# Moving split weights out to DRAM and back in 48 paced pieces instead of eight whole transfers

## The chip, the cores and the metric

The kernel runs on one core of one Trainium2 chip. The metric is the device time of one execution in microseconds (us). The times shown for the kernel before are three runs; the profile is one further execution.

## What is computed

A macaron block over 2048 tokens of width 256 (8 sequences of 256): a feed-forward half, an attention part, and the same feed-forward half again, with the same weights both times.

```python
x = L0_attn_hidden_states                        # (8, 256, 256)
x = x + 0.5 * ffn(layernorm(x), gate_w, w1, w2, w3, sw1, sw2, sw3)
x = x + attn(layernorm(x), Wq, Wk, Wv, ...)
x = x + 0.5 * ffn(layernorm(x), gate_w, w1, w2, w3, sw1, sw2, sw3)

# ffn: 8 experts, the top 2 of each token, hidden width 176, plus a shared expert
scores = sigmoid(xt @ gate_w.T)
h = einsum('td,edh->eth', xt, w1); u = einsum('td,edh->eth', xt, w3)
y = einsum('eth,ehd->etd', silu(h) * u, w2)
return einsum('etd,te->td', y, combine) + silu(xt @ sw1) * (xt @ sw3) @ sw2

# attn: q, k, v by a projection, a convolution of 4 taps and silu; then per step and head
S = S * exp(g); delta = (v - k @ S) * beta; S = S + outer(k, delta); o = q @ S
```

## The kernel before

**Split weights.** Every product is computed in three matmuls of a "high" and a "low" part (`acc3`, lines 378 to 380), so each weight is held twice: `w13h` and `w13l` (128 partitions, 9 experts, 352 columns; two halves `k` each, 1584 KB a tile) and `w2h` and `w2l` (88 partitions, 9 experts, 256 columns; two halves each, 792 KB a tile). The ninth expert is the shared one. The eight tiles are made once, ahead of the first feed-forward half. Attention needs their room, so they are written to DRAM (`kept_...`, L1000, issued by ScalarE, "ACTq" in the rows) during the first feed-forward half and read back into other places of SBUF during attention (`bring_back`, L423 to L433, issued by SyncE, "SPq").

**A feed-forward half** runs 62 jobs of 128 rows: 46 tiles of rows sorted by expert and 16 tiles of the shared expert; in the first half the order is 12 shared, 46 sorted, 4 shared. Iteration q of the loop does the up product of job q on TensorE (PE), the transpose of the input of job q+2 (L611), the transpose of the hidden rows of job q-1 (L648) and the down product of job q-2. ScalarE (ACT) follows with silu (L1009), two casts (L1017, L1024) and the copy of the result (L1033). VectorE (DVE) makes the low parts. Sorted rows are loaded by SyncE, `xin<-sorted_x` (L451, 128 KB a tile, a ring of four), and results stored by it, `sorted_y<-ysb` (L457, 128 KB). GpSimd (POOL) scatters the rows before (L1282) and gathers results (L1295). All transfers of a core share 16 DMA engines.

**The eight transfers out** are issued in ScalarE's loop, after the result copy of iterations 20, 23, ..., 41. VectorE waits for their landing at the end of the half.

**Attention's chunk steps.** After projections, convolution and the triangular inverse, eight steps c = 0 to 7 walk along the sequence. PE does in iteration c, in this order: predict(c) (L809), within(c-1) (L815, signals `o_ok`), turn(c-2) (L825, `ot_ok`), deltas(c) (L837, `d_ok`), across (L844), update(c) (L849, `su_ok`), the transposes of the next layernorm (L867), project_out(c-2), across again and the scores. ACT's copy `dlt` (L1173) comes once a step, after deltas. DVE signals `on_ok` when the normalised output of a step is written. These steps hold many small matmuls of 32 x 32. A weight tile may come back only where `qkv` or `silug` has been read, which is what the counts waited for by `bring_back` say.

**Order of the queues.** Each engine runs its instructions in the order written. On SyncE `bring_back` stands between the loads of the inverse and `sorted_tiles(1)`, whose first load waits for GpSimd's scatter. PE waits for all eight tiles (`back13`, `back2`) only at the first up and down product of the second half.

Of the kernel before, what the change touches and what calls it, by code (L numbers as in the profile page):

```python
# [10 lines left out]
F32 = mybir.dt.float32  # L11
# [61 lines left out]
POS1 = 4  # L73
PAIRS = E // 2
LATE = 3
LN2 = 3


# [56 lines left out]
def macaron(nc, x, wq, wk, wv, wg, wa, wb, wo, cwq, cwk, cwv, a_log, dt_bias, nw, gate_w,  # L135
# [184 lines left out]

    Q0, G0 = FA + 4 * NT * VD, FA
    t1 = weights(1, [Q0, Q0 + W13B, Q0 + 2 * W13B, G0], [BR + i * SL for i in range(4)])
    UPS = [-(-(i + 1) * W13B // (4 * NG * FEAT)) for i in range(3)] + [-(-W13B // (4 * NG * VD))]
    DOWNS = -(-W2B // (4 * NG * H * CH))
    xn2 = at("xn2", 16 * KB, [P, NT, D])
    xhi2 = at("xhi2", 32 * KB, [P, KD, NG * P], F32R)
    xlo2 = at("xlo2", 34 * KB, [P, KD, NG * P], F32R)
# [71 lines left out]
    def _(sp):  # L399
# [17 lines left out]
                             w2[:, k * HH:(k + 1) * HH, :].rearrange("e p d -> p e d")).then_inc(s["rw_2"], 16)  # L417

        def bring_back():
            t = ffn[1]  # L420
            ups = [("w13h", 0), ("w13h", 1), ("w13l", 0)]
            sp.wait_ge(s["ot_ok"], NG * UPS[0])
            sp.dma_start(t["w13h"][0][:, :, :].bitcast(F32), kept["w13h"][0]).then_inc(s["back13"], 16)  # L423
            sp.wait_ge(s["on_ok"], UPS[3])
            sp.dma_start(t["w13l"][1][:, :, :].bitcast(F32), kept["w13l"][1]).then_inc(s["back13"], 16)
            sp.wait_ge(s["o_ok"], DOWNS)
            for name in ("w2h", "w2l"):
                for k in range(2):
                    sp.dma_start(t[name][k][:, :, :].bitcast(F32), kept[name][k]).then_inc(s["back2"], 16)
            for i in (1, 2):  # L430
                name, k = ups[i]
                sp.wait_ge(s["ot_ok"], NG * UPS[i])
                sp.dma_start(t[name][k][:, :, :].bitcast(F32), kept[name][k]).then_inc(s["back13"], 16)  # L433

        def clear_sorted(g):
            sp.wait_ge(s["zero_ok"], 1)
# [106 lines left out]
    def _(pe):  # L543
# [49 lines left out]
        def feed_forward(f):  # L593
            t = ffn[f]
            expert = {}

            def turn_in(q):
                kind, i = JOBS[f][q]
                x_ = turned(f, q)
                if kind == "ex":  # L600
                    pe.wait_ge(s[f"xin{i % XR}"], 16 * (used(NX, XR, i % XR) * f + i // XR + 1))
                    rows = t["xin"][:, i % XR, :]
                else:
                    rows = xn2[:, i, :]
                if x_ >= 2:
                    pe.wait_ge(s["xl_ok"], x_ - 1)
                if f == 1 and q < 2:
                    pe.wait_ge(s["l2_lo"], NC)
                    pe.wait_ge(s["l2_sc"], NC)
                for k in range(KD):  # L610
                    mm = pe.transpose(ps[:, 2 + x_ % 2, k * P:(k + 1) * P], rows[:, k * P:(k + 1) * P],  # L611
                                      ident[:, C_ID:C_ID + P])
                mm.then_inc(s["t1_ok"], 1)

            def up(q):
                kind, i = JOBS[f][q]
                if q == 0 and f == 0:
                    pe.wait_ge(s["wlo_sh"], 1)
                if q == 0 and f == 1:
                    pe.wait_ge(s["back13"], 16 * 4)  # L620
                    pe.wait_ge(s["posi_ok"], NG + 1)
                if f == 0 and q == FIRST[0][0]:
                    pe.wait_ge(s["wlo_p"], PAIRS - LATE + 1)
                    pe.wait_ge(s["wlo_v"], LATE - 1)
                if q >= 2:
                    pe.wait_ge(s["a_ok"], NJ * f + q - 1)
                dst = ps[:, q % 2, 0:UP]
                if kind == "sh" and f == 0:
                    pe.wait_ge(s["xlo_ok"], i // 2 + 1)
                    xs = [(xhi[:, k, i * P:(i + 1) * P], xlo[:, k, i * P:(i + 1) * P]) for k in range(KD)]  # L630
                else:
                    x_ = turned(f, q)
                    pe.wait_ge(s["xl_ok"], x_ + 1)
                    xs = [(t["xh"][:, x_ % XS, k, :], t["xl"][:, x_ % XS, k, :]) for k in range(KD)]
                e = E if kind == "sh" else bass.ds(expert[i], 1)
                for k in range(KD):
                    wh, wl = t["w13h"][k][:, e, :], t["w13l"][k][:, e, :]
                    if kind == "ex":
                        wh, wl = wh.rearrange("p o c -> p (o c)"), wl.rearrange("p o c -> p (o c)")
                    mm = acc3(pe, dst, xs[k][0], xs[k][1], wh, wl, k == 0, k == KD - 1)  # L640
                mm.then_inc(s["up_ok"], 1)

            def turn_hidden(q):
                pe.wait_ge(s["a_ok"], NJ * f + q + 1)
                if q >= 2:
                    pe.wait_ge(s["al_ok"], NJ * f + q - 1)
                for k in range(2):
                    mm = pe.transpose(ps[0:HH, 4 + q % 2, k * P:(k + 1) * P], t["a"][:, q % 2, k * HH:(k + 1) * HH],  # L648
                                      ident[:, C_ID:C_ID + P])
                mm.then_inc(s["t2_ok"], 1)  # L650

            def down(q):
                kind, i = JOBS[f][q]
                if q == 0 and f == 0:
                    pe.wait_ge(s["wlo_sh"], 2)
                if q == 0 and f == 1:
                    pe.wait_ge(s["back2"], 16 * 4)
                    pe.wait_ge(s["wo_ev"], NT)
                if f == 0 and q == FIRST[0][0]:
                    pe.wait_ge(s["wlo_v"], LATE + 1)  # L660
                pe.wait_ge(s["al_ok"], NJ * f + q + 1)
                if q >= 2:
                    pe.wait_ge(*evicted(f, q - 2))
                dst = ps[:, 6 + q % 2, 0:D]
                e = E if kind == "sh" else bass.ds(expert[i], 1)
                for k in range(2):
                    wh, wl = t["w2h"][k][:, e, :], t["w2l"][k][:, e, :]
                    if kind == "ex":
                        wh, wl = wh.rearrange("p o c -> p (o c)"), wl.rearrange("p o c -> p (o c)")
                    mm = acc3(pe, dst, t["ah"][:, q % 2, k, :], t["al"][:, q % 2, k, :], wh, wl, k == 0, k == 1)  # L670
                mm.then_inc(s["dn_ok"], 1)

            if f == 1:
                turn_in(0)
                turn_in(1)
            for q in range(NJ + 2):
                if q == POS1:
                    positions(f, 1)
                for g in range(NG):
                    if q == FIRST[f][g] - 1:  # L680
                        pe.wait_ge(s["owner_ok"], NG * f + g + 1)
                        _, regs = nc.values_load_multi_w_load_instructions(
                            t["owner"][0:1, g, 0:GX], engines=[pe.engine], min_val=0, max_val=E - 1,
                            skip_runtime_bounds_check_because="a count of experts, cut off at the last one on VectorE")
                        expert.update({g * GX + j: v for j, v in enumerate(regs)})
                if q < NJ:
                    up(q)
                if q + 2 in TURNED[f]:
                    turn_in(q + 2)
                if 1 <= q <= NJ:  # L690
                    turn_hidden(q - 1)
                if q >= 2:
                    down(q - 2)
# [239 lines left out]
    def _(act):  # L933
# [58 lines left out]
            act.wait_ge(s["rw_2"], 32)  # L992
            act.copy(ffn[0]["w2h"][k][:, 0:E, :], ffn[0]["r2"][k][:, 0:E, :]).then_inc(s["whi_2"], 1)

        def keep(name, k):

            act.wait_ge(s["wlo_sh"], 2)
            act.wait_ge(s["wlo_p"], PAIRS - LATE + 1)
            act.wait_ge(s["wlo_v"], LATE + 1)
            act.dma_start(kept[name][k], ffn[0][name][k][:, :, :].bitcast(F32)).then_inc(s["kept_ok"], 16)  # L1000

        def feed_forward(f):
            t = ffn[f]
# [34 lines left out]
            for q in range(NJ + 2):  # L1038
                if q < NJ:
                    silu(q)  # L1040
                if q + 2 in TURNED[f]:
                    high_in(q + 2)
                if 1 <= q <= NJ:
                    high_hidden(q - 1)
                if q >= 2 and JOBS[f][q - 2][0] == "ex":
                    result(q - 2)
                if f == 0 and q in (0, 1):
                    high_pair(q + 2)
                if f == 0 and q in (2, 3):
                    high_down(q - 2)  # L1050
                for i, (name, k) in enumerate(itertools.product(("w13h", "w13l", "w2h", "w2l"), range(2))):
                    if f == 0 and q == FIRST[0][0] + 8 + 3 * i:
                        keep(name, k)

        def store_results():
            for c in range(NC):
# [355 lines left out]
    def _(v):  # L1412
# [140 lines left out]
        def feed_forward(f):  # L1553
# [77 lines left out]
                    combine(n)  # L1631
            v.wait_ge(s["cmb_ok"], NT * (f + 1))
            if f == 0:
                v.wait_ge(s["kept_ok"], 16 * 8)
                v.sem_inc(s["moe_ok"], 1)

        def convolve():
# [312 lines left out]
```

## Time and profile before

| | us |
|---|---|
| Median of 3 runs | 760.14 (757.71 to 769.13) |
| The profiled execution | 756.58 |
| Its span, first to last instruction | 754.8 |
| First feed-forward half's loop and tail | about 58 to 230 |
| Chunk steps | about 434 to 590 |
| Second feed-forward half's loop | from about 596 |
| DMA traffic of the whole run | 85.01 MB |
| PE / DVE / ACT / POOL busy | 68% / 63% / 38% / 33% |

In the rows a line starts with a time in us from the span's start where the view is one of time. "busy" is what an engine executed; the bracket at the end is its idle time just before and what ended it. "issue" is a wait for which the profile shows no releaser.

### The profile page before, as it was taken

How to read it: one execution, taken by the hardware profiler on the slowest of the kernel's cores; microseconds unless marked ns; L12 is line 12 of the kernel's file. 1: busy time of each engine (PE TensorE's matmuls, PEld its weight loads, DVE VectorE, ACT ScalarE, POOL GpSimd, SP SyncE). 2: the span in 40 equal slices, each digit the busy share in tenths (PEclk: the TensorE clock that was granted, in tenths of full speed). 3: DMA queues.
4: the chain of work that ended last, by engine and by line, in shares of the span. 5: the costliest groups of instructions: out<-in, count | busy, mean ns of one | idle time of the engine just before them, and what ended most of it. 6: DMA issues, size and time to landing. Idle time of an engine off the chain costs nothing.

```text
span 754.8 us, 18518 instructions
## 1 busy us (share of the span) xinstructions
PE 511.6 (68%) x7054; PEld 461.6 (61%) x7054; DVE 474.6 (63%) x984; ACT 288.7 (38%) x716; POOL 248.3 (33%) x231
## 2 busy tenths in 40 slices
PE   2778988679922899574200077877575779999993
PEld 1268977579911798443200066766465569999992
DVE  5888533237656468899799336858367375446665
ACT  4552544335504588930100021223152425555540
POOL 1558500044073100299199900000003543005135
PEclk9879989879965799878755569989895689999996
DMA  9983577476230000002500550023822324437435
GB/s 232 316 317 123 169 257 264 135 205 188 94 90 21 1 1 2 0 2 38 132 0 0 124 46 5 4 89 110 186 87 93 105 67 163 124 118 210 134 91 161
DMA packets 76312, 85.01 MB, mean 113 GB/s; under 512 B 33748, under 2 KB 68996, under 8 KB 74244
## 3 DMA queue, kind: packets, MB, share of 16 engines
q1 hardware_dynamic: 66536, 54.76, 25.8%
q0 software_dynamic: 6144, 16.79, 6.9%
q10 hardware_dynamic: 3548, 12.28, 5.2%
q8 instruction: 60, 0.98, 0.6%
q14 instruction: 24, 0.20, 0.1%
HBM read 42.35 MB, written 41.45 MB: 111 GB/s over the span
## 4 chain that ended last, share of the span: by engine, by line
PE 48%; DVE 18%; POOL 10%; DMA 10%; issue 9%; ACT 4%; SPq 1%; DVEq 0%; POOLq 0%; ACTq 0%
PE ps L378 11%; PE ps L379 10%; PE ps L380 10%; DMA xin<-sorted_x 6%; POOL yg L1295 3%; PE ps L648 3%; PE ps L611 3%; POOL U L1380 3%; POOL tmpP L1374 3%; PE ps L849 2%; PE ps L837 2%; DVE ysum L1641 2%; PE ps L809 2%; DMA yg<-sorted_y,posi 1%; PE ps L815 1%
## 5 line engine op out<-in xcount | busy, mean ns | idle before, releaser
L1282 POOL DMA_INDIRECT sorted_x<-xn,posi x64 | 67.1, 1049 | 181.6 <-DVE posi L1541 163.0
L1295 POOL DMA_INDIRECT yg<-sorted_y,posi x64 | 61.7, 964 | 195.3 <-DMA sorted_y<-ysb 156.9
L1560 DVE TENSOR_TENSOR a<-sil,ps 128x176 f32<-128x176 f32 x124 | 41.7, 336 | 116.5 <-ACT sil L1009 115.2
L378 PE MATMUL ps<-w2h,al 88*128 (+1 forms) x248 | 83.7, 338 | 0.8 <-DVE al L1573 0.8
L1009 ACT ACTIVATE sil<-ps 128x176 f32<-128x176 f32 x124 | 39.4, 318 | 109.6 <-PE ps L380 109.5
L378 PE MATMUL ps<-w13h,xl 128*128 (+1 forms) x216 | 73.6, 341 | 8.2 <-issue 7.6
L380 PE MATMUL ps<-w13h,xh 128*128 (+1 forms) x216 | 72.7, 337 | 0.0
L379 PE MATMUL ps<-w13l,xh 128*128 (+1 forms) x216 | 72.6, 336 | 0.0
L379 PE MATMUL ps<-w2l,ah 88*128 (+1 forms) x248 | 72.4, 292 | 0.0
L380 PE MATMUL ps<-w2h,ah 88*128 (+1 forms) x248 | 72.0, 290 | 0.0
L837 PE MATMUL ps<-R,tt 32*32 32x64 f32 x768 | 15.0, 228 | 73.4 <-DVE R L1789 69.0
L837 PEld LDWEIGHTS ps<-R,tt 32*32 32x32 f32 x768 | 13.1, 113 | 75.0 <-issue 75.0
L648 PE MATMUL ps<-ident,a 128*88 128x128 f32 x248 | 50.5, 287 | 10.7 <-DVE a L1560 10.7
L1566 DVE TENSOR_TENSOR xl<-ps,xh 128x256 fp32r<-128x256 f32 x108 | 45.8, 424 | 16.7 <-ACT xh L1017 15.6
L1573 DVE TENSOR_TENSOR al<-ps,ah 88x256 fp32r<-88x256 f32 x124 | 51.1, 412 | 1.2 <-ACT ah L1024 0.8
L378 PEld LDWEIGHTS ps<-w2h,al 88*128 88x128 f32 x248 | 49.9, 201 | 3.1 <-DVE al L1573 2.8
L1024 ACT CAST ah<-ps 88x256 fp32r<-88x256 f32 x124 | 46.1, 372 | 12.5 <-PE ps L648 12.0
L379 PEld LDWEIGHTS ps<-w2l,ah 88*128 88x128 f32 x248 | 50.0, 202 | 0.0
L380 PEld LDWEIGHTS ps<-w2h,ah 88*128 88x128 f32 x248 | 49.5, 200 | 0.0
L378 PEld LDWEIGHTS ps<-w13h,xl 128*128 128x128 f32 x216 | 43.1, 200 | 9.3 <-issue 9.2
L1033 ACT COPY ysb<-ps 128x256 f32<-128x256 f32 x92 | 34.3, 373 | 30.6 <-PE ps L380 30.3
L611 PE MATMUL ps<-ident,xin 128*128 128x128 f32 x184 | 37.2, 285 | 12.9 <-DMA xin<-sorted_x 12.9
(232 smaller groups left out, 1382.4 us busy)
## 6 DMA issues: line engine op xcount, KB each, us to landing
xin<-sorted_x SPq DMA_DIRECT2D x92, 128.0 KB
sorted_y<-ysb SPq DMA_DIRECT2D x92, 128.0 KB
sorted_x<-zero SPq DMA_DIRECT2D x8, 736.0 KB, 14.2
kept_w13h<-w13h ACTq DMA_DIRECT2D x2, 1584.0 KB
kept_w13l<-w13l ACTq DMA_DIRECT2D x2, 1584.0 KB
w13h<-kept_w13h SPq DMA_DIRECT2D x2, 1584.0 KB, 17.1
w13l<-kept_w13l SPq DMA_DIRECT2D x2, 1584.0 KB, 6.8
r<-in_L_ffn_w_dram SPq DMA_DIRECT2D x16, 176.0 KB, 5.5
```

Of the source, the lines that this page charges most:

```text
L378: pe.matmul(dst, ll, rh, start=start, stop=False, **kw)
L379: pe.matmul(dst, lh, rl, start=False, stop=False, **kw)
L380: return pe.matmul(dst, lh, rh, start=False, stop=stop, **kw)
L611: mm = pe.transpose(ps[:, 2 + x_ % 2, k * P:(k + 1) * P], rows[:, k * P:(k + 1) * P], ident[:, C_ID:C_ID + P])
L648: mm = pe.transpose(ps[0:HH, 4 + q % 2, k * P:(k + 1) * P], t["a"][:, q % 2, k * HH:(k + 1) * HH], ident[:, C_ID:C_ID + P])
L837: mm = pe.matmul(ps[r, 2 + g, v], tt[r, (c * NG + g) * H + h, :], R[r, g, v], start=True, stop=True)
L1024: act.copy(t["ah"][:, q % 2, :, :], ps[0:HH, 4 + q % 2, 0:D].rearrange("p (k t) -> p k t", k=2)).then_inc(s["ah_ok"], 1)
L1282: pool.indirect_dma_start(sorted_x[g][:, :], bass.IndirectOffsetOnAxis(ap=ffn[f]["posi"][:, g, n * TOP + k:n * TOP + k + 1], axis=0), rows ...
L1295: pool.indirect_dma_start(t["yg"][:, slot % GR, :], None, sorted_y[g][:, :], bass.IndirectOffsetOnAxis(ap=ffn[f]["posi"][:, g, n * TOP + k ...
L1560: v.tensor_tensor(t["a"][:, q % 2, :], t["sil"][:, q % 2, :], ps[:, q % 2, HID:UP], ALU.mult).then_inc(s["a_ok"], 1)
L1566: v.tensor_tensor(t["xl"][:, x_ % XS, :, :], ps[:, 2 + x_ % 2, 0:D].rearrange("p (k t) -> p k t", k=KD), t["xh"][:, x_ % XS, :, :].bitcast ...
L1573: v.tensor_tensor(t["al"][:, q % 2, :, :], ps[0:HH, 4 + q % 2, 0:D].rearrange("p (k t) -> p k t", k=2), t["ah"][:, q % 2, :, :].bitcast(F3 ...
```

## The change

Going out, ScalarE issues one piece in each of the iterations 14 to 61 of the first half: 36 of one expert of `w13h` or `w13l` (176 KB) and then 12 of three experts of `w2h` or `w2l` (264 KB). Coming back, SyncE fetches the same 48 pieces while the chunk steps run. Each piece has its own least step, from the rows of `qkv` or `silug` that it overwrites, and within a step the pieces stand behind waits for `o_ok`, `ot_ok`, `d_ok`, `su_ok` and `on_ok`. The waits of VectorE and PE count 48 pieces instead of eight. No arithmetic changes.

```diff
+KEPT = 4 * NE + 4 * 3
...
-            t = ffn[1]
+
+
             ups = [("w13h", 0), ("w13h", 1), ("w13l", 0)]
-            sp.wait_ge(s["ot_ok"], NG * UPS[0])
-            sp.dma_start(t["w13h"][0][:, :, :].bitcast(F32), kept["w13h"][0]).then_inc(s["back13"], 16)
-            sp.wait_ge(s["on_ok"], UPS[3])
-            sp.dma_start(t["w13l"][1][:, :, :].bitcast(F32), kept["w13l"][1]).then_inc(s["back13"], 16)
-            sp.wait_ge(s["o_ok"], DOWNS)
-            for name in ("w2h", "w2l"):
-                for k in range(2):
-                    sp.dma_start(t[name][k][:, :, :].bitcast(F32), kept[name][k]).then_inc(s["back2"], 16)
-            for i in (1, 2):
-                name, k = ups[i]
-                sp.wait_ge(s["ot_ok"], NG * UPS[i])
-                sp.dma_start(t[name][k][:, :, :].bitcast(F32), kept[name][k]).then_inc(s["back13"], 16)
+            downs = [("w2h", 0), ("w2h", 1), ("w2l", 0), ("w2l", 1)]
+
+            def fetch_up(name, k, e):
+                sp.dma_start(ffn[1][name][k][:, e, :].bitcast(F32), kept[name][k][:, e, :]).then_inc(s["back13"], 16)
+
+            def fetch_down(name, k, c):
+                es = slice(c // 2 * 3, c // 2 * 3 + 3)
+                sp.dma_start(ffn[1][name][k][:, es, :].bitcast(F32), kept[name][k][:, es, :]).then_inc(s["back2"], 16)
+
+            for c in range(NC):
+                sp.wait_ge(s["o_ok"], c + 1)
+                if c in (1, 3, 5):
+                    fetch_down(*downs[0], c)
+                    fetch_down(*downs[1], c)
+                if c > 0:
+                    sp.wait_ge(s["ot_ok"], NG * c)
+                    mine = [i for i in range(3 * NE) if ((i + 1) * UP - 1) // (NG * FEAT) == c - 1]
+                    for i in mine[:2]:
+                        fetch_up(*ups[i // NE], i % NE)
+                    sp.wait_ge(s["d_ok"], min(c + 2, NC))
+                    for i in mine[2:3]:
+                        fetch_up(*ups[i // NE], i % NE)
+                    sp.wait_ge(s["su_ok"], min(c + 2, NC - 1))
+                    for i in mine[3:]:
+                        fetch_up(*ups[i // NE], i % NE)
+                if c in (1, 3, 5):
+                    fetch_down(*downs[2], c)
+                    fetch_down(*downs[3], c)
+                sp.wait_ge(s["on_ok"], c + 1)
+                for e in range(NE):
+                    if ((e + 1) * UP - 1) // (NG * VD) == c:
+                        fetch_up("w13l", 1, e)
...
-        def keep(name, k):
-
-            act.wait_ge(s["wlo_sh"], 2)
-            act.wait_ge(s["wlo_p"], PAIRS - LATE + 1)
-            act.wait_ge(s["wlo_v"], LATE + 1)
-            act.dma_start(kept[name][k], ffn[0][name][k][:, :, :].bitcast(F32)).then_inc(s["kept_ok"], 16)
+        def keep(i):
+
+            if i == 0:
+                act.wait_ge(s["wlo_sh"], 2)
+                act.wait_ge(s["wlo_p"], PAIRS - LATE + 1)
+                act.wait_ge(s["wlo_v"], LATE + 1)
+            name, k = (("w13h", "w13l") if i < 4 * NE else ("w2h", "w2l"))[i % 4 // 2], i % 2
+            es = slice(i // 4, i // 4 + 1) if i < 4 * NE else slice((i - 4 * NE) // 4 * 3, (i - 4 * NE) // 4 * 3 + 3)
+            act.dma_start(kept[name][k][:, es, :], ffn[0][name][k][:, es, :].bitcast(F32)).then_inc(s["kept_ok"], 16)
...
-                for i, (name, k) in enumerate(itertools.product(("w13h", "w13l", "w2h", "w2l"), range(2))):
-                    if f == 0 and q == FIRST[0][0] + 8 + 3 * i:
-                        keep(name, k)
+                if f == 0 and 0 <= q - FIRST[0][0] - 2 < KEPT:
+                    keep(q - FIRST[0][0] - 2)
```

On ScalarE, in the first half, before (`kept_w13h0` is the DRAM copy, `128x3168` the nine experts of one half): the transfer stands once in three iterations, the first in iteration 20.

```order
L1033 COPY ysb_0_87<-ps 128x256 [waits yst2,dn_ok]
L1000 DMA kept_w13h0<-w13h0_0_67 128x3168 [waits wlo_v,wlo_p,wlo_sh]
L1009 ACTIVATE sil_0_83<-ps 128x176 [waits a_ok,up_ok]
L1017 CAST xh_0_81<-ps 128x256 [waits up_ok,t1_ok]
L1024 CAST ah_0_85<-ps 88x256 [waits dn_ok,t2_ok]
L1033 COPY ysb_0_87<-ps 128x256 [waits yst3,dn_ok]
```

On ScalarE now, in iterations 14 and 15 (the same instructions have other line numbers):

```order
L1056 COPY ysb_0_87<-ps 128x256 [waits dn_ok]
L1023 DMA kept_w13h0<-w13h0_0_67 128x352 [waits wlo_v,wlo_p,wlo_sh]
L1032 ACTIVATE sil_0_83<-ps 128x176 [waits a_ok,up_ok]
L1040 CAST xh_0_81<-ps 128x256 [waits up_ok,t1_ok]
L1047 CAST ah_0_85<-ps 88x256 [waits dn_ok,t2_ok]
L1056 COPY ysb_0_87<-ps 128x256 [waits dn_ok]
L1023 DMA kept_w13h1<-w13h1_0_68 128x352
```

Every iteration now holds one issue, of a ninth of a `w13` tile or a third of a `w2` tile, and the first comes six iterations earlier.

On SyncE in the chunk steps, before, all that comes back:

```order
L423 DMA w13h0_1_166<-kept_w13h0 128x3168 [waits ot_ok,inv_r]
L425 DMA w13l1_1_169<-kept_w13l1 128x3168 [waits on_ok]
L429 DMA w2h0_1_170<-kept_w2h0 88x2304 [waits o_ok]
L429 DMA w2h1_1_171<-kept_w2h1 88x2304
L429 DMA w2l0_1_172<-kept_w2l0 88x2304
L429 DMA w2l1_1_173<-kept_w2l1 88x2304
L433 DMA w13h1_1_167<-kept_w13h1 128x3168 [waits ot_ok]
L433 DMA w13l0_1_168<-kept_w13l0 128x3168 [waits ot_ok]
```

On SyncE now, the pieces of c = 0 and c = 1 (12 of the 48):

```order
L425 DMA w13l1_1_169<-kept_w13l1 128x352 [waits on_ok,o_ok,inv_r]
L425 DMA w13l1_1_169<-kept_w13l1 128x352
L429 DMA w2h0_1_170<-kept_w2h0 88x768 [waits o_ok]
L429 DMA w2h1_1_171<-kept_w2h1 88x768
L425 DMA w13h0_1_166<-kept_w13h0 128x352 [waits ot_ok]
L425 DMA w13h0_1_166<-kept_w13h0 128x352
L425 DMA w13h0_1_166<-kept_w13h0 128x352 [waits d_ok]
L425 DMA w13h0_1_166<-kept_w13h0 128x352 [waits su_ok]
L429 DMA w2l0_1_172<-kept_w2l0 88x768
L429 DMA w2l1_1_173<-kept_w2l1 88x768
L425 DMA w13l1_1_169<-kept_w13l1 128x352 [waits on_ok]
L425 DMA w13l1_1_169<-kept_w13l1 128x352
```

The first fetch no longer waits for `ot_ok` of the third output step but for `on_ok` of the first, and the same 9504 KB are spread over c = 0 to 7, at most two pieces standing together but for the places where a `su_ok` piece is followed by two `w2l` pieces.

## Rows read from the trace of the kernel before

**Rows 1.** The page: PE's busy time and instructions; the queue of instruction loads.

```profile
PE 511.6 (68%) x7054; PEld 461.6 (61%) x7054; DVE 474.6 (63%) x984; ACT 288.7 (38%) x716; POOL 248.3 (33%) x231
q8 instruction: 60, 0.98, 0.6%
```

**Rows 2.** The chain that ended last, 90 to 180 us: shares, then start and length.

```profile
by line: DMA xin<-sorted_x 48.0%; PE ps L378 11.3%; PE ps L379 10.8%; PE ps L380 10.1%; issue 6.8%; PE ps L611 6.5%; PE ps L648 4.9%; ACT ysb L1033 0.8%; SPq L457 0.7%
...
132.81 5.72 issue
...
155.93 8.47 DMA xin<-sorted_x
...
166.61 6.78 DMA xin<-sorted_x
```

**Rows 3.** The last two transfers out: issue time in ns (min/median/max), their starts.

```profile
L1000 ACTq DMA_DIRECT2D kept_w2l<-w2l x2: 289/290/290, 155.2 to 165.9; - x2
```

**Rows 4.** ScalarE in order of time, around a transfer out, and behind the last one.

```profile
93.72 0.37 ACT L1033 COPY ysb<-ps 128x256 f32<-128x256 f32 x1 [0.30 <-PE ps L380]
93.81 0.35 ACTq L1000 DMA_DIRECT2D kept_w13h<-w13h  x1
94.69 0.32 ACT L1009 ACTIVATE sil<-ps 128x176 f32<-128x176 f32 x1 [0.59 <-PE ps L380]
...
175.81 0.32 ACT L1009 ACTIVATE sil<-ps 128x176 f32<-128x176 f32 x1 [0.60 <-PE ps L380]
```

**Rows 5.** Waits of PE, 64 to 205 us: total, times, longest.

```profile
PE ps L611 <- DMA xin<-sorted_x: 12.9, 6, 3.2
```

**Rows 6.** Stretches of the first half: length, busy time by engine, clock, DMA share, GB/s.

```profile
90.00:94.00 4.00, 4.00 (x32) 3.96 (x31) 2.05 (x6) 2.37 (x8) 0.00 (x0) 1.00 0.41 125
...
103.00:112.00 9.00, 9.00 (x52) 8.64 (x52) 3.39 (x9) 4.30 (x14) 0.00 (x0) 0.74 0.68 253
154.00:165.00 11.00, 8.65 (x49) 8.24 (x48) 3.25 (x9) 3.70 (x12) 7.60 (x8) 0.78 0.75 206
174.00:184.00 10.00, 10.00 (x77) 9.90 (x77) 7.64 (x22) 5.85 (x19) 3.81 (x4) 1.00 0.56 174
```

**Rows 7.** ScalarE's silu in the second half, 21 jobs apart.

```profile
669.07 0.32 ACT L1009 ACTIVATE sil<-ps 128x176 f32<-128x176 f32 x1 [2.01 <-PE ps L380]
...
713.44 0.32 ACT L1009 ACTIVATE sil<-ps 128x176 f32<-128x176 f32 x1 [0.58 <-PE ps L380]
```

**Rows 8.** The chain that ended last, in the chunk steps.

```profile
494.68 4.03 issue
530.88 6.17 issue
```

**Rows 9.** ScalarE's copy of the deltas, once a step: c = 3 to 7.

```profile
477.88 0.80 ACT L1173 COPY dlt<-ps 128x768 f32<-128x768 f32 x1 [1.35 <-PE ps L837]
493.29 0.80 ACT L1173 COPY dlt<-ps 128x768 f32<-128x768 f32 x1 [1.68 <-PE ps L837]
512.97 0.80 ACT L1173 COPY dlt<-ps 128x768 f32<-128x768 f32 x1 [1.46 <-PE ps L837]
529.62 0.80 ACT L1173 COPY dlt<-ps 128x768 f32<-128x768 f32 x1 [3.27 <-PE ps L837]
554.71 0.80 ACT L1173 COPY dlt<-ps 128x768 f32<-128x768 f32 x1 [1.67 <-PE ps L837]
```

**Rows 10.** SyncE's issues of what comes back.

```profile
490.81 0.34 SPq L423 DMA_DIRECT2D w13h<-kept_w13h  x1
...
527.89 0.43 SPq L433 DMA_DIRECT2D w13h<-kept_w13h  x1
```

**Rows 11.** The two `w13h` transfers back, issue to landing.

```profile
DMA to landing us min/median/max: 8.0/17.1/26.1
```

**Rows 12.** Stretches of the chunk steps: without and with traffic.

```profile
471.00:486.40 15.40, 12.29 (x518) 10.68 (x511) 12.38 (x26) 4.31 (x10) 0.00 (x0) 1.00 0.02 5
521.50:547.60 26.10, 14.81 (x521) 12.94 (x522) 12.52 (x28) 4.67 (x11) 0.00 (x0) 0.87 0.82 208
```

More of the change, by code:

```diff
@@ L322, in macaron @@
     t1 = weights(1, [Q0, Q0 + W13B, Q0 + 2 * W13B, G0], [BR + i * SL for i in range(4)])
-    UPS = [-(-(i + 1) * W13B // (4 * NG * FEAT)) for i in range(3)] + [-(-W13B // (4 * NG * VD))]
-    DOWNS = -(-W2B // (4 * NG * H * CH))
     xn2 = at("xn2", 16 * KB, [P, NT, D])
@@ L619, in up @@
                 if q == 0 and f == 1:
-                    pe.wait_ge(s["back13"], 16 * 4)
+                    pe.wait_ge(s["back13"], 16 * 4 * NE)
                     pe.wait_ge(s["posi_ok"], NG + 1)
@@ L656, in down @@
                 if q == 0 and f == 1:
-                    pe.wait_ge(s["back2"], 16 * 4)
+                    pe.wait_ge(s["back2"], 16 * 4 * 3)
                     pe.wait_ge(s["wo_ev"], NT)
@@ L1633, in feed_forward @@
             if f == 0:
-                v.wait_ge(s["kept_ok"], 16 * 8)
+                v.wait_ge(s["kept_ok"], 16 * KEPT)
                 v.sem_inc(s["moe_ok"], 1)
```

## The prediction

> **What bounds the kernel now.** I read the chain that ended last by stretches, then the waits of the engine it names, then the same stretch by windows.
>
> In the sorted part of the first feed-forward half PE is the bound: in 174 to 184 us it is busy 10.00 of 10.00 us at a granted clock of 1.00, while DMA moves 174 GB/s [rows 6]. The pitch of a job without disturbance is shown by the second half, which does the same loads, stores and gathers but keeps nothing: silu starts 21 jobs apart at 669.07 and 713.44, so (713.44 - 669.07)/21 = 2.11 us [rows 7]. In the first half the silus at 94.69 and 175.81 are 25 jobs apart [rows 4]: 81.1 us, where 25 x 2.11 = 52.8. So **28.3 us are lost there**. The chain says to what: 48.0% of its 90 us, 43.2 us, lies in loads of `xin`, with pieces of 8.47 us from 155.93 and 6.78 us from 166.61, and 5.72 us in an "issue" wait from 132.81 [rows 2]. The last two transfers out are issued between 155.2 and 165.9 [rows 3], each under a microsecond ahead of such a load. A load issued into a burst lands late, PE idles (12.9 us in six waits [rows 5], plus the 5.72), and then runs slower: the granted clock is 0.74 in 103 to 112 us, where PE is never idle [rows 6], a mix of its 2.4 GHz and 1.2 GHz levels after the idle time ahead of it. Idle time is some 19 us, the slower clock the other 9.
>
> In the chunk steps PE also waits, mostly for "issue". The copy of the deltas marks the steps: 15.41, 19.68, 16.65 and 25.09 us from c = 3 to c = 7 [rows 9]. The first of these is without traffic (DMA share 0.02 [rows 12]); against it the three others lose 4.3, 1.2 and 9.7, together **15.2 us**. The first `w13h` is fetched at 490.81 [rows 10], lands 8.0 us later [rows 11], and an issue wait of 4.03 starts at 494.68; the second is fetched at 527.89, lands 26.1 us later behind the `w2` tiles, and one of 6.17 starts at 530.88 [rows 8]. I read these waits as PE's own instructions arriving late. The queue of instruction loads shows 60 packets and 0.98 MB over the span, and PE has 14,108 matmuls and weight loads [rows 1], at most 235 of them to a packet. A chunk step holds 521 + 522 [rows 12], so it uses up 4.4 packets in 15 us, and whatever holds one up holds PE up.
>
> **Going out.** Eight ScalarE issues become 48 in iterations 14 to 61. The issue of 0.35 us at 93.81 begins while the result copy runs (93.72 to 94.09), and the silu behind it starts on time at 94.69 after 0.59 us of idle time, waiting for PE [rows 4]. So 40 more issues of 0.29 to 0.35 us [rows 3, 4] cost nothing on ScalarE as long as they stay under about 0.9 us (93.81 to 94.69); beyond it silu is late and PE with it.
>
> The bytes are the same, so what changes is how long a load of `xin` stands behind them. Moving 125 GB/s took a share of 0.41 [rows 6], 305 GB/s for a share of 1. A piece of 176 KB is then about 0.6 us and one of 264 KB 0.9 us, against 5.2 us for a whole `w13` tile. A load issued at 155.93 and landed after 8.47 us made PE wait; the longest such wait is 3.2 us [rows 2, 5], so loads have some 5 us of room. A piece takes less than 1 us of it. I take 2 us as what is left of the 28.3. Bounds: 0 (no load is ever late) and 11: the two longest loads fall into 154 to 165 and just behind it, where GpSimd also has eight gathers in flight and the share is already 0.75 at 206 GB/s [rows 2, 6]; should the gathers be the cause of these, about two fifths of the loss stays. I stay near 0 because 174 to 184 has gathers too, a share of 0.56 and no stall. **Gain 26 us.**
>
> At the end of the half 12 pieces of `w2` fall on the last sorted tiles. VectorE waits for their landing only behind the tail of GpSimd's last 16 gathers, which hides it. The last result store may stand behind one piece: 0.5 us, bounds 0 and 1.
>
> A rule of the Trainium skill speaks against this change. Its page "DMA: Bandwidth & Descriptors", section "Bandwidth", wants transfers batched to 1 MiB or more, and its fit there, 2.0 us plus bytes over 436 GB/s, gives a piece of 176 KB 2.4 us, more than a job. By that the pieces would queue up by 0.3 us a job, some 14 us at the end of the loop. That is still inside the tail, so by the rule too the sum is the same; no row here times one piece.
>
> **Coming back.** SyncE issues 48 instead of eight; nothing else stands in its queue until the first load of the second half, which waits for GpSimd's scatter anyway, so the added waits for `d_ok`, `su_ok` and `on_ok` hold up fetches alone. The last piece is asked for in step 7, before the second half begins at about 596: nothing new is late there. The price is on PE's instruction packets. At 208 GB/s [rows 12] 9504 KB are 47 us of traffic, spread over about 105 us: a share of 0.45, in steps that had none before (c = 0 to 3) as well. Seven steps use 7 x 4.4 = 31 packets. If one that meets traffic waits for half of the one or two pieces ahead, about 0.45 us, that is 31 x 0.45 x 0.45 = 6.3 us. Bounds: 0, and 21, since before 15.2 us were lost under 8.0 + 26.1 us of landings [rows 11], 0.45 us for each, and 47 x 0.45 = 21 (740 for the whole). I take 6, nearer to the low end, because each wait before was as long as several whole transfers, which no longer exist. **Gain 15.2 - 6 = 9 us.** The last transfer back before, from about 563, met no dense stretch: 0.
>
> **Sum.** 756.6 (the profiled execution's own time) - 26 - 9 + 0.5 = 722 us. The median of the runs lies 3.6 us above that execution: 725.
>
> **Rivals.**
> - *Chunk steps gain nothing*: the same bytes are spread under every instruction packet. For it: PE needs its packets all the time and steps 0 to 3 were free of traffic. Against it: the longest waits are under the longest bursts [rows 8, 11]. 725 + 9 = 734; 741 with some late loads as well.
> - *The waits are not the traffic's doing.* The Trainium skill, page "Runtime: NRT & Kernel Launch", section "Instruction fetch mechanics", calls the cost of crossing an instruction block mostly hidden. A mechanism by which they stay in this kernel is that PE issues these small matmuls at its own limit; the 15.2 us then stay, and the time is again 734. The rows speak against it: steps of nearly equal instruction counts take 15.4 and 26.1 us [rows 12].
> - *Gathers, not the transfers out, made the late loads*: 9 us stay in the first half, 734; with the first rival 743.
> - *Slower: a piece in every job starves the loads.* Without pieces the share is 0.41; 176 KB a job add 0.28, 264 KB 0.41, the gathers 0.15. That is up to 0.97 where they meet. If small pieces take twice the DMA time, the sum passes 1, each load is later than the one before, PE idles in every job and its clock drops as in rows 6. It decides from a pitch of 2.11 + 35/48 = 2.84 us, at which all is eaten up. At 3.2 us over 48 jobs the time is 725 + 48 x 1.1 = 778. Against it: the loop would need (256 + 176)/2.11 = 205 GB/s, with `w2` pieces 246, and 253 were moved in 103 to 112 us [rows 6].
> - *The change doesn't do what it says*: SyncE falls behind its waits in the chunk steps and its pieces pile up to bursts again: chunk steps as before, 734.
>
> **How the numbers follow.** The forecast and its near misses hold 0.66; the four cases at 734 together 0.22; two of them at once (741 to 743) 0.06; a loop that is starved a little, 745 to 760, 0.03; slower, 778, 0.03. The range takes in the lower bounds, 725 - 2 - 6 = 717, rounded down to 715, and reaches past the second group to 741; it leaves out about 0.15. A measurement of this kernel can tell about 2% from no change, 745 to 775: faster 0.91, within 0.05, slower 0.04.
>
> **What the profile after would show.** Right: silu pitch 2.11 to 2.2 us from iteration 14 to the end of the first half, hardly any PE wait for `xin`, and a granted clock of 1.00 there; silu after each issue with its idle time of 0.2 us or more left. Chunk steps of 14 to 16.5 us each, all nearly alike, with issue waits of 1 to 2 us in place of 4 and 6. Wrong: waits for `xin` of a few tenths in many jobs; ScalarE issues near 1 us; chunk steps over 17 us, or issue waits above 3 us under pieces that pile up.

## The result: 734.85 us, 0.967 of the time before

| | before | after |
|---|---|---|
| Median (lowest to highest) | 760.83 us (757.71 to 769.13, 4 runs) | 734.85 us (731.43 to 737.45, 4 runs) |
| Ratio, 95% interval | | 0.9669 (0.9611 to 0.9727) |
| Profiled execution: its time / span | 756.58 / 754.8 | 731.43 / 729.6 |
| Start of the last silu of the first half's loop (us) | 208.6 | 188.7 |
| Deltas copy of c = 0 to that of c = 7 (us) | 117.6 | 110.6 |

Ratios leave out the runs that lie more than 1.5% above the fastest of the same kernel, and so do the times of e5, e6 and e7 below, which leaves three of the six runs of e5, three of e6 and five of e7.

On a second chip the same pair gave 0.953 (0.946 to 0.961). The profiled execution was 25.2 us shorter: 19.93 in the loop of the first half and 7.01 in the chunk steps, less 1.96 between the two and plus 0.22 behind them. The forecast had 26 and 9.

**First half.** The chain that ended last, 90 to 200 us (start, length), against [rows 2]:

```profile
by line: PE ps L377 18.4%; PE ps L378 18.3%; PE ps L379 17.8%; DMA xin<-sorted_x 15.8%; PE ps L631 7.2%; PE ps L668 7.2%; POOL yg L1317 6.9%; issue 4.4%; DMA sorted_y<-ysb 3.4%; ACT ysb L1056 0.7%; SPq L477 0.3%; POOLq L1316 0.0%
...
121.22 1.79 issue
...
136.26 4.83 DMA xin<-sorted_x
...
147.55 6.67 DMA xin<-sorted_x
...
164.34 5.90 DMA xin<-sorted_x
```

Loads of `xin` hold 17.4 us of this chain (15.8% of 110 us), not 43.2 (of 90 us); six late ones have become three. In the kernel before, four of the six stand ahead of the first gather of GpSimd; three of these four, and that gather (start, length):

```profile
94.49 7.56 DMA xin<-sorted_x
113.33 7.55 DMA xin<-sorted_x
...
145.33 7.36 DMA xin<-sorted_x
...
153.91 0.98 POOL L1295 DMA_INDIRECT yg<-sorted_y,posi  x1 [66.13 <-DMA sorted_y<-ysb]
```

So whole transfers make loads late without any gather beside them. The matching waits of PE, 64 to 200 us (total, times, longest), against [rows 5]:

```profile
PE ps L631 <- DMA xin<-sorted_x: 4.2, 3, 2.2
PE ps L377 <- issue: 2.6, 2, 1.8
```

In the window shown here in which no gather runs, the pieces cost nothing. The windows (length, busy by engine, clock, DMA share, GB/s), against [rows 6]:

```profile
94.00:103.00 9.00, 9.00 (x70) 8.90 (x69) 4.10 (x12) 5.05 (x17) 0.00 (x0) 1.00 0.65 205
...
128.00:150.00 22.00, 21.52 (x162) 20.87 (x161) 12.33 (x35) 12.51 (x41) 9.56 (x10) 1.00 0.77 239
```

From 94 to 103 us PE never idles, at a clock of 1.00, with 205 GB/s moved. The prediction had worked out 205 for two tiles and a `w13` piece a job, with a KB as 1000 bytes; with 1024 it is 210. From 128 to 150 us, with ten gathers beside the pieces, PE is idle for 0.48 us. ScalarE around a piece, against [rows 4], and the issue times of two of the four groups of pieces (ns, min/median/max) against [rows 3]:

```profile
95.87 0.37 ACT L1056 COPY ysb<-ps 128x256 f32<-128x256 f32 x1 [0.29 <-PE ps L379]
95.88 0.33 ACTq L1023 DMA_DIRECT2D kept_w13l<-w13l  x1
96.84 0.32 ACT L1032 ACTIVATE sil<-ps 128x176 f32<-128x176 f32 x1 [0.59 <-PE ps L379]
```

```profile
L1023 ACTq DMA_DIRECT2D kept_w13h<-w13h x18: 326/326/355, 80.9 to 159.4; - x18
...
L1023 ACTq DMA_DIRECT2D kept_w2h<-w2h x6: 289/289/561, 165.7 to 185.8; - x6
```

The silu keeps its 0.59 us of idle time, and no issue of any group is above 0.56 us.

**Chunk steps.** ScalarE's deltas copy, c = 3 to 7, against [rows 9]:

```profile
461.76 0.80 ACT L1195 COPY dlt<-ps 128x768 f32<-128x768 f32 x1 [1.35 <-PE ps L857]
477.72 0.80 ACT L1195 COPY dlt<-ps 128x768 f32<-128x768 f32 x1 [1.96 <-PE ps L857]
496.05 0.80 ACT L1195 COPY dlt<-ps 128x768 f32<-128x768 f32 x1 [1.74 <-PE ps L857]
510.92 0.80 ACT L1195 COPY dlt<-ps 128x768 f32<-128x768 f32 x1 [1.49 <-PE ps L857]
529.73 0.80 ACT L1195 COPY dlt<-ps 128x768 f32<-128x768 f32 x1 [1.67 <-PE ps L857]
```

15.96, 18.33, 14.87 and 18.81 us, where it was 15.41, 19.68, 16.65 and 25.09: not alike, but the worst is gone. The chain's longest issue waits, against [rows 8], and the landing time of the 36 `w13` pieces (us, min/median/max), against [rows 11]:

```profile
479.11 2.38 issue
512.18 2.74 issue
```

```profile
DMA to landing us min/median/max: 2.2/2.7/4.9
```

### The profile page after: what moved, and what is told of

Same layout as the page of the kernel before. It is cut to its first block, busy times and chain, and to the rows that moved or that the text cites. A ratio compares the mean times of both kernels' runs of the same rounds, so it can differ in the third digit from the quotient of the medians.

```text
span 729.6 us, 18597 instructions
## 1 busy us (share of the span) xinstructions
PE 508.5 (70%) x7054; PEld 458.4 (63%) x7054; DVE 474.2 (65%) x984; ACT 288.2 (40%) x716; POOL 246.8 (34%) x231
## 4 chain that ended last, share of the span: by engine, by line
PE 53%; DVE 18%; POOL 10%; issue 7%; DMA 7%; ACT 4%; SPq 1%; POOLq 0%; DVEq 0%; ACTq 0%
PE ps L377 12%; PE ps L378 11%; PE ps L379 11%; PE ps L668 3%; PE ps L631 3%; DMA xin<-sorted_x 3%; POOL U L1402 3%; POOL tmpP L1396 3%; POOL yg L1317 2%; PE ps L869 2%; PE ps L857 2%; DVE ysum L1663 2%; PE ps L829 2%; POOL qkv L1386 1%; DVE qkv L1742 1%
## 5 line engine op out<-in xcount | busy, mean ns | idle before, releaser
L1032 ACT ACTIVATE sil<-ps 128x176 f32<-128x176 f32 x124 | 39.3, 317 | 102.6 <-PE ps L379 102.4
L857 PEld LDWEIGHTS ps<-R,tt 32*32 32x32 f32 x768 | 13.7, 119 | 73.6 <-issue 73.1
L1047 ACT CAST ah<-ps 88x256 fp32r<-88x256 f32 x124 | 46.0, 371 | 13.2 <-PE ps L668 12.8
L574 PE MATMUL ps<-ident,xn 128*128 128x128 f32 x64 | 14.5, 396 | 45.2 <-DVE xn L1473 44.6
## 6 DMA issues: line engine op xcount, KB each, us to landing
sorted_x<-zero SPq DMA_DIRECT2D x8, 736.0 KB, 13.9
```

The source lines that it names most:

```text
L857: mm = pe.matmul(ps[r, 2 + g, v], tt[r, (c * NG + g) * H + h, :], R[r, g, v], start=True, stop=True)
L1032: act.activation(t["sil"][:, q % 2, :], ps[:, q % 2, 0:HID], ACT.Silu).then_inc(s["silu_ok"], 1)
L1047: act.copy(t["ah"][:, q % 2, :, :], ps[0:HH, 4 + q % 2, 0:D].rearrange("p (k t) -> p k t", k=2)).then_inc(s["ah_ok"], 1)
```

## The experiments

Times are medians; a ratio is to the kernel before, run on the same chip. e1 to e4, e5 to e8 and e9 to e12 were made on one chip each, the three chips not being the same. "Loop" is the start of the first half's last silu, "steps" the time from the deltas copy of c = 0 to that of c = 7, both from one profiled execution (us).

| | Going out | Coming back | Time | Ratio (95%) | Loop | Steps |
|---|---|---|---|---|---|---|
| before | 8 | 8 | | 1 | 208.6 | 117.6 |
| after | 48 | 48 | 734.9 | 0.967 (0.961-0.973) | 188.7 | 110.6 |
| e1 | 48 | 8 | 734.1 | 0.963 (0.958-0.969) | 185.3 | 115.2 |
| e2 | 8 | 48 | 753.8 | 0.989 (0.985-0.993) | 209.7 | 115.5 |
| e3 | 48 | 8, all late | 735.1 (one run) | | 186.3 | 99.7 |
| e4 | 48, none in 38-50 | 48 | 726.5 | 0.953 (0.949-0.957) | 182.8 | 106.6 |
| e5 | 48 | 48 | 726.6 | 0.953 (0.946-0.961) | 191.5 | 111.0 |
| e6 | 48 | 8 | 733.4 | 0.969 (0.961-0.978) | 185.5 | 113.5 |
| e7 | 48, none in 38-50 | 8 | 731.9 | 0.963 (0.957-0.968) | 187.7 | 115.1 |
| e8 | as e7 | 27 w13 paced, 5 whole late | 717.4 | 0.946 (0.941-0.951) | 185.2 | 100.3 |
| e9 | as e7 | 36 w13 paced, w2 late | 718.3 | 0.941 (0.935-0.948) | 187.7 | 101.5 |
| e10 | as e7 | w2 paced, w13 late | 723.3 | 0.951 (0.942-0.959) | 185.0 | 103.8 |
| e11 | as e7 | all paced, w2 by single experts | 722.3 | 0.945 (0.937-0.952) | 187.1 | 107.6 |
| e12 | 24 of three experts | as e8 | 720.6 | 0.946 (0.940-0.953) | 186.5 | 101.9 |

### One part at a time: e1, e2, then e5 and e6 beside each other

e1 and e6 are one and the same kernel: the changed one with `bring_back` and its counts from before. e2 takes `keep` and its places from before; e5 is the changed kernel again. The counts of e1 and e6:

```diff
-                    pe.wait_ge(s["back13"], 16 * 4 * NE)
+                    pe.wait_ge(s["back13"], 16 * 4)
...
-                    pe.wait_ge(s["back2"], 16 * 4 * 3)
+                    pe.wait_ge(s["back2"], 16 * 4)
```

> The 48 pieces going out, the eight whole transfers coming back as before. Theory: the two halves of the change are separate; the first feed-forward half ends 18 us earlier, the steps from c = 3 to c = 7 take 15.4, 19.7, 16.7 and 25.1 us as before, and the time is about 743 (ratio 0.976). Rival: part of what was gained in the first half is lost or given back later, and the sum of the two halves alone is not the whole: 738 or 749.

> Eight whole transfers going out as before, 48 paced pieces coming back. Theory: only the chunk steps change, from 117.6 us between the copies of the deltas of c = 0 and c = 7 to about 110.6; time about 754 (ratio 0.991). Rival: the pieces coming back gain nothing by themselves, ratio 1.00.

> The changed kernel once more, on the same chip as the next three. Theory: 0.967 of the time before, as measured; first half with 5 to 11 us of excess over 2.11 us a job, chunk steps about 110 us from c = 0 to c = 7.

> Pieces going out, whole transfers coming back, beside the full change on one chip. Theory (the two parts add up): the full change is faster than this by about 8 us, what the part coming back gave by itself, so this is at 0.977 if the full change is at 0.967. Rival (once the first part is in, the pieces coming back give little more): both within 3 us of each other, as the ratios 0.963 and 0.967 of two chips have it.

e2's time came as expected, 8.8 us less. Its profile did not: the steps took 115.5 us and not the expected 110.6, only 2.1 less than before. e1 gained 28.5 us by its median, more than the 22.6 between its profiled execution and the one before, and set beside the ratio of the whole change from another chip (0.963 and 0.967) it looked as if the part coming back added nothing.

On one chip the whole change (0.953) is ahead of the part going out (0.969) by 6.9 us of the medians, and each of the three runs of e5 is faster than each of e6. So the part coming back gives something on top of the other; that the two add up fits, but the size is loose. The profiles say the same of the steps. Paced pieces gave 110.6, 115.5, 106.6 and 111.0 us (after, e2, e4, e5), 110.9 in the mean; whole transfers 117.6, 115.2, 113.5 and 115.1 (before, e1, e6, e7), 115.4 in the mean. That is 4.4 us, where the first pair of profiles had 7.0. What looked like an interaction came from comparing ratios of two chips: the changed kernel itself has 0.967 on one and 0.953 on another.

### Without traffic in the chunk steps: e3

```diff
         def bring_back():
             t = ffn[1]
+            sp.wait_ge(s["on_ok"], NC)
```

> The 48 pieces going out; the eight whole transfers back all wait for the normalised output of the last step (on_ok 8), so the chunk steps run without any transfer. Theory (PE's instructions arrive late under traffic): no issue wait in the chunk steps above 1.8 us, steps of 12 to 15.4 us, about 100 to 102 us from c = 0 to c = 7 in place of 110.6; the second half starts 20 to 35 us later than it otherwise would, since 9504 KB at 208 to 284 GB/s are then waited for. Rival (the waits belong to the small matmuls): issue waits of 2 to 6 us stay in the steps c = 4 to 7, and those steps stay at 16 to 25 us.

The steps took 99.7 us, each 11.6 to 15.0 (one run, one profile). Two windows over six steps each, the changed kernel and then e3:

```profile
431.00:529.70 98.70, 77.20 (x3070) 68.43 (x3062) 65.79 (x125) 25.22 (x58) 0.00 (x0) 0.91 0.34 96
```

```profile
426.00:514.00 88.00, 69.03 (x3056) 61.13 (x3048) 64.81 (x125) 25.43 (x58) 0.00 (x0) 1.00 0.02 5
```

For nearly the same matmuls PE is busy 77.2 against 69.0 us: the granted clock is 0.91 against 1.00. The waits of PE for "issue" in the same stretches (total, times, longest), the changed kernel and then e3:

```profile
PE ps L869 <- issue: 9.2, 5, 2.7
PE ps L835 <- issue: 4.7, 5, 1.7
...
PE ps L864 <- issue: 3.1, 2, 1.6
```

```profile
PE ps L851 <- issue: 6.0, 5, 1.3
PE ps L846 <- issue: 3.2, 2, 1.7
...
PE ps L817 <- issue: 2.6, 2, 1.5
```

With the small groups (1.0 and 1.9) that is 18.0 against 13.7 us. Issue waits of up to 1.7 us belong to these steps even with hardly any traffic (5 GB/s); the changed kernel has 4.3 us more of waits and some 8 us more of busy time, which show as 10.7 (98.7 against 88.0), since part of either lies beside other waits. The five profiles with all pieces paced (after, e2, e4, e5, e11) have 17.1 to 20.9 us of issue waits in six steps, so that much traffic does lengthen them. That it does so by holding up PE's instruction loads fits, but no run separates the two. The late transfers then cost a wait at the second half:

```profile
PE ps L379 <- DMA w13l<-kept_w13l: 19.5, 1, 19.5
```

The first issue and the first silu of the second half in e3:

```profile
534.10 0.34 SPq L425 DMA_DIRECT2D w13h<-kept_w13h  x1
...
577.64 0.32 ACT L1014 ACTIVATE sil<-ps 128x176 f32<-128x176 f32 x1 [19.97 <-PE ps L381]
```

Of the 43.5 us between them 19.5 are waited, so by my estimate about half of the 9504 KB would land unseen.

### Out of the gather's iterations: e4 and e7

```diff
+SLOTS = sorted(list(range(14, 27)) * 2 + list(range(27, 38)) + list(range(51, 62)))
...
-                if f == 0 and 0 <= q - FIRST[0][0] - 2 < KEPT:
-                    keep(q - FIRST[0][0] - 2)
+                for i in range(KEPT):
+                    if f == 0 and q == SLOTS[i]:
+                        keep(i)
```

> The change with other iterations for the pieces going out: two each in iterations 14 to 26, one in 27 to 37, none in 38 to 50 where GpSimd gathers, one in 51 to 61. Theory (the gathers beside the pieces made the loads late): the stalls of 0.7 and 3.4 us in that stretch vanish, first half 4 to 5 us shorter, time about 730 (ratio to before 0.960). Rival (any dense stretch of pieces does it): the pairs in 14 to 26 bring as many stalls as the gap takes away, ratio 0.967 or above.

> No pieces going out in the gather's iterations, and whole transfers coming back. Theory (the parts add up): 8 us slower than the same with paced pieces coming back, about 0.963 of before. Rival: within 3 us of it, 0.953 to 0.957.

In jobs 38 to 50, beside the gathers, the silus lost 4.9, 7.0, 2.8, 4.1 and 0.7 us in sum over 2.11 a job in the five profiles with pieces there (after, e5, e1, e6, e3), and 0.1 to 2.0 in the six profiles with these places (e4, e7 to e11). So pieces beside gathers do cost something as a rule. But the pairs in 14 to 26 bring stalls of their own, and the loop ends at 187.5 us on average with pieces among the gathers and at 185.9 without: 1.6 us, less than these profiles scatter. By time it is unclear: 0.963 against 0.969 with whole transfers back, 0.953 against 0.953 (another chip) with paced ones.

### What may come back during the steps: e8 to e11

e8 paces three `w13` tiles and sends the rest behind the last output; e9 paces all four; e10 paces `w2` alone. The late part of e8:

```diff
+            sp.wait_ge(s["ot_ok"], NG * 7)
+            sp.dma_start(ffn[1]["w13l"][0][:, :, :].bitcast(F32), kept["w13l"][0]).then_inc(s["back13"], 16)
+            for name in ("w2h", "w2l"):
+                for k in range(2):
+                    sp.dma_start(ffn[1][name][k][:, :, :].bitcast(F32), kept[name][k]).then_inc(s["back2"], 16)
```

e11 paces everything and splits the `w2` pieces:

```diff
-                sp.dma_start(ffn[1][name][k][:, es, :].bitcast(F32), kept[name][k][:, es, :]).then_inc(s["back2"], 16)
+                    for e in range(c // 2 * 3, c // 2 * 3 + 3):
+                        sp.dma_start(ffn[1][name][k][:, e, :].bitcast(F32), kept[name][k][:, e, :]).then_inc(s["back2"], 16)
```

> No pieces going out in the gather's iterations; coming back, w13h and w13l1 in 27 paced pieces during the chunk steps, w13l0 and the four w2 tiles whole behind the last normalised output (4752 KB). Theory: the late half lands within the 23 us between that point and the first up product, since with all 9504 KB late the wait was 19.5 us and the landing took about 39; the chunk steps see half the traffic and take about 103 us in place of 106.6: about 3 us less than with all pieces paced, ratio 0.949. Rival: the late transfers delay GpSimd's scatter and the first loads of the second half, and the time is the same or a few us more.

> As the kernel with no pieces in the gather's iterations, but of what comes back only the 36 w13 pieces are paced; the four w2 tiles come whole behind the last normalised output. Theory (the w2 pieces do the harm in the chunk steps: 264 KB in 88 rows, two together): steps from c = 0 to c = 7 in 100 to 101.5 us, as with 27 w13 pieces (100.3), time about 718. Rival (harm goes by the bytes): 6336 KB of 9504 give two thirds of the 6.9 us over the clean 99.7, so 104.3 us.

> The reverse: the 12 w2 pieces paced as in the change, the four w13 tiles whole behind the last normalised output. Theory: the steps keep their excess, 105 to 108 us, though only a third of the bytes comes in them, with issue waits above 2 us in the steps that hold w2 pieces; PE then waits about 3 us for w13 at the second half (6336 KB at 245 GB/s are 26 us, for 23 us of room). Rival (by bytes): 102 us.

> All paced as in the change (no pieces going out in the gather's iterations), but w2 in 36 pieces of one expert, three behind each of o_ok, ot_ok, d_ok and su_ok in steps 1, 3 and 5. If two w2 pieces of 264 KB standing together do the harm, the steps take 102 to 104 us instead of 106.6; if it is any w2 traffic (88 partitions), they stay at 106 to 108.

Six steps with 27 `w13` pieces (e8), then 36 (e9), then 12 `w2` pieces (e10), then e12 below, whose fetches are those of e8, line for line:

```profile
426.00:514.00 88.00, 69.06 (x3047) 61.07 (x3042) 65.23 (x126) 25.15 (x59) 0.00 (x0) 1.00 0.22 60
```

```profile
428.00:518.00 90.00, 70.24 (x3054) 61.47 (x3046) 65.43 (x125) 25.43 (x58) 0.00 (x0) 1.00 0.25 68
```

```profile
426.70:518.60 91.90, 72.45 (x3070) 64.47 (x3062) 65.38 (x125) 25.36 (x59) 0.00 (x0) 0.96 0.15 40
```

```profile
427.00:517.00 90.00, 72.56 (x3054) 63.76 (x3046) 65.27 (x126) 25.25 (x58) 0.00 (x0) 0.96 0.22 59
```

All profiles side by side, from the deltas copy of c = 1 to that of c = 7 (x3068 to x3070 matmuls each; us):

| Kernel, what comes back in the steps | Length | Issue waits of PE | PE busy | Granted clock |
|---|---|---|---|---|
| e3, nothing | 88.2 | 13.7 | 69.2 | 1.00 |
| e8, 27 `w13` pieces | 88.3 | 14.0 | 69.4 | 1.00 |
| e12, the same 27 | 90.2 | 13.2 | 72.8 | 0.96 |
| e9, 36 `w13` pieces | 90.2 | 15.3 | 70.4 | 1.00 |
| e10, 12 `w2` pieces | 91.9 | 15.4 | 72.4 | 0.96 |
| after, e5, e4, e2: all 48 | 98.7, 99.5, 95.0, 102.6 | 18.0, 20.0, 17.1, 20.9 | 77.2, 75.2, 73.8, 78.4 | 0.91, 0.93, 0.95, 0.90 |
| e11, all, `w2` in 36 | 95.9 | 17.6 | 74.6 | 0.95 |
| before, e1, e6, e7: eight whole | 104.2, 103.0, 101.6, 103.4 | 26.0, 23.2, 21.0, 22.5 | 74.5, 76.1, 76.9, 77.5 | 0.93, 0.92, 0.92, 0.92 |

Three readings follow. First, pacing shortens the issue waits, from 23.2 to 19.0 us in the mean of four profiles each, and leaves PE's busy time alone (76.2 and 76.1): what it gains in the steps is waits, not clock. Second, the clock doesn't follow the sum of the issue waits: e12 has the fewest and a clock of 0.96, e9 has as many as e10 and a clock of 1.00. What lowered it in e12 and not in e8, with the same fetches, stays open.

Third, over e3's 99.7 us from c = 0 to c = 7, 4752 KB of `w13` cost 0.6 (e8) or 2.2 us (e12), 6336 KB cost 1.8 and 3168 KB of `w2` (e10) cost 4.1. By bytes alone, at e9's price, the `w2` would have cost about 1. That `w2` pieces do more harm is not shown, though: the same fetches scatter by 1.6 us between e8 and e12, and by 8.9 between the four profiles with all 48. In e10 each of six steps gets two `w2` pieces: two of these steps took 16.3 and 16.7 us, where e3 had 14.7 and 14.9, and the other four 14.1 to 15.0, where e3 had 13.9 to 15.0. Smaller `w2` pieces gave 107.6 us, inside the scatter. If there is such a harm, the 88 partitions, the places written and the moments of the fetches are all left as its cause.

e10 also missed on the wait: PE waits for no weight at its second half, where 3 us were expected for 6336 KB late, so more fits there than the half that e3 suggested. By time e8 (0.946), e9 (0.941), e11 (0.945) and e12 (0.946) can't be told apart, and e10 (0.951) overlaps them: none of these choices is shown to be better, only that all are at or below the ratio of the changed kernel.

### Coarser pieces out: e12

```diff
-KEPT = 4 * NE + 4 * 3
+KEPT = 4 * 3 + 4 * 3
+SLOTS = list(range(14, 38, 2)) + list(range(50, 62))
```

> The fastest version so far (27 paced w13 pieces back, the rest late, ratio 0.946), with the transfers out in 24 pieces of three experts: 12 of 528 KB of w13 in every second iteration from 14 to 36, 12 of 264 KB of w2 in 50 to 61. Theory (a load of xin has some 5 us of room, a piece of 528 KB takes 1.7 us): no more stalls than with pieces of 176 KB, excess of the first half 4 to 7 us, ratio 0.944 to 0.948. Rival (only the finest pieces keep the loads in time): excess above 10 us, ratio above 0.953.

As expected: 0.946, like e8, with a loop end of 186.5. Pieces of 528 KB do as well here as pieces of 176 KB; where between 528 and the 792 KB of a whole `w2` tile the loads begin to be late was not tried.

## Why the prediction was right, and where its terms were off

- **The number.** The range of 715 to 741 holds 734.85; the forecast of 725 was 10 us too low. 26 us of the median were gained where 35 were forecast, because both large terms gave less than their price. 734 is also where four of the rivals stood, which I gave 0.22 together, against 0.66 for the forecast and its near misses. The time alone does not decide between them; the profiles and e1, e2, e5 and e6 do.
- **The loss was misread.** The silus at 94.69 and 175.81 [rows 4] are those of jobs 21 and 45, 24 apart and not 25. So 81.1 - 24 x 2.11 = 30.5 us were lost, not 28.3.
- **Late loads behind whole transfers are the loss of the first half**: right. The five profiles with the change's first half end the loop 19.9, 17.1, 23.3, 23.1 and 22.3 us earlier (after, e5, e1, e6, e3). What is left was mis-sized: I took 2, and by the loop's end of the first pair 30.5 - 19.9 = 10.6 stayed, just inside the upper bound of 11.
- **Of that rest, 1.4 us was never the transfers'.** One job boundary stays long everywhere. PE's issue wait at 132.81 [rows 2] stands at the start of iteration 34, one job before the second group's first, where the code has PE read 23 expert numbers into registers. The silu steps there are 8.99 us before, 4.23 after, and 3.54 in the second half, which has no pieces: 1.4 over a job without any of this traffic. My control for the pitch [rows 7] began just behind that boundary and left it out.
- **The gathers** I priced as a bound because 174 to 184 us had gathers without a stall [rows 6]. But GpSimd ran only four there in 10 us, not eight in 11, and no piece stood beside them. Beside pieces the jobs lost 0.7 to 7.0 us. The bound itself rested on a misreading: 6.78 us is not the second longest load, since 7.56, 7.55 and 7.36 us stand earlier, where no gather ran. The rival that put part of the late loads down to gathers is refuted for these, and partly right for what stayed.
- **ScalarE's 40 further issues cost nothing**: right, 0.29 to 0.56 us each, silu on time.
- **The tail hides the last pieces**: right, but the last store before the gathers took 3.69 us in the chain, where the same one took 1.68 before: 2 us where I had 0.5.
- **Chunk steps, 6 us left of 15.2**: mis-sized. The gain was 7.0 by the first pair of profiles and 4.4 by the means of four each, and not 9. Against e3's steps the loss before was 17.9, of which 10.9 is left. The term that was off is the price of a held-up packet, taken as half a piece's time alone: 4.3 us of longer waits are near it (6.3), but PE's busy time for the same matmuls is 8 us longer than in e3 (4.6 to 9.2 in the four profiles), which I had counted in the first half and forgotten here. That the waits are late instructions, the mechanism that I gave, stays open.
- **One sign of being wrong came up.** I had said that steps of 14 to 16.5 us would be right and steps over 17 us wrong; from c = 3 on they were 14.9 to 18.8, two of them over 17 (18.33 and 18.81). No issue wait was above 3 us, which was the other sign; the longest was 2.74. So the bursts are gone, but not the loss.
- **SyncE's added waits hold up no one**: right; the second half's first load started 45.6 us behind the last deltas copy, 45.0 before.
- **The 1 MiB rule** of the Trainium skill ("DMA: Bandwidth & Descriptors", section "Bandwidth") does not decide here. Cutting the transfers below it made the kernel faster: what they delay counted for more than their own rate. The fit that I quoted stands in that page's section "Anatomy of one DMA — SWDGE (gpsimd) path" and is for transfers issued by GpSimd. It would give 2.4 us for 176 KB, an estimate; the `w13` pieces that SyncE fetched landed in 2.2 to 4.9 us, with a median of 2.7.
- **"Mostly hidden"**, as the page "Runtime: NRT & Kernel Launch" of the Trainium skill calls the cost of crossing an instruction block (section "Instruction fetch mechanics"): no run here can show whether it holds. Even e3, without traffic, has 13.7 us of issue waits in six steps, but the trace doesn't tell what these are.

## What to carry to other kernels

Ask of a bulk transfer what small load stands behind it, not only how fast it runs itself: cut it so that one piece takes less than the room of that load. Finer pieces than that gained nothing here. Beside other bursts (gathers) put as little bulk traffic as the room allows. When a wait is priced, compare the busy time of the same instructions with and without the traffic too: a slower clock does not show among the waits. And profile one kernel more than once before a difference of a few us is put down to a cause.

## What the runs showed of the hardware that was not expected

- Issue waits of PE in dense small matmuls are there almost without DMA traffic (5 GB/s): 12 in the six steps of e3, 13.7 us in all, up to 1.7 us. 60 GB/s of `w13` pieces hardly lengthened them (14.0 in e8, 13.2 in e12), 92 to 99 GB/s of all pieces did (17.1 to 20.9 in after, e2, e4, e5 and e11), and whole transfers most (21.0 to 26.0).
- For the same 3069 or so matmuls PE was busy 69.2 to 70.4 us where the granted clock was 1.00, the 2.4 GHz level (e3, e8, e9), 72.4 and 72.8 at 0.96 (e10, e12), and 77.2 at 0.91 (after), a mix with the 1.2 GHz level. The sum of the issue waits does not say which it will be: 15.3 us went with 1.00 (e9), 13.2 with 0.96 (e12).
- A load of 128 KB issued 0.68 us behind a whole transfer of 1584 KB took 7.56 us (at 94.49), with no gather running.
- One kernel's chunk steps differed by 8.9 us between four profiles of the same fetches (106.6 to 115.5), and the changed kernel's median by 8.3 us between two chips (734.9 and 726.6), as much as one of the two effects under study.
